# Field products: looped blocks of 10 fields, and weights loaded as whole rows and transposed on VectorE

### What is the reference?

```python
# r_inputs x: (512, 50, 32) float32, bilinear_kernel w: (50, 32, 32) float32
proj = jnp.einsum('bfe,feg->bfg', x, w)
out = proj[:, :, None, :] * x[:, None, :, :]      # (512, 50, 50, 32)
return out.reshape(512, 2500, 32)                 # 163.84 MB
```

### What does the change do?

TensorE and ScalarE work in loops over blocks of 10 fields. The first block stays in four small lots of its own; ScalarE copies each later block of x to a fixed tile, which TensorE transposes. The weights of fields 4 to 35 and 18 to 49 are loaded as 32 rows of 4 KB each, into a part of the ring that is not yet in use, on ScalarE's queue, and VectorE turns each group with one block transpose ahead of its first product. The products are cut at chunks and at multiples of 10 fields. The chunks, the ring and the stores are as they were.

```diff
-LOTS = [1, 3] + [4] * 49
-BANKS = 6
+BLOCK = 10
+FIRST = [(0, 1, 1024, 4), (1, 4, 0, 3), (4, 8, 512, 2), (8, 10, 1024, 0)]
...
-    cuts = sorted({a for a, _ in lots} | {a for a, _ in chunks} | set(range(0, FIELDS, F)) | {FIELDS})
+    cuts = sorted({a for a, _ in chunks} | {a for a, _, _, _ in FIRST} | set(range(0, FIELDS + 1, BLOCK)))
...
+    w_whole = w.rearrange("f e g -> f (e g)")
...
+        low, high = DIRECT, F - E
+        raw = ring[0:E, (RING - 2) * ROW:(RING - 2) * ROW + 2 * E * E]
...
# SyncE
-                sp.dma_start(w_fields[:, 4:F, :], w_rows[:, 4:F, :]).then_inc(w_loaded, 16)
...
# VectorE, ahead of its first product
+                dve.wait_ge(w_low_loaded, 16)
+                nc.vector.transpose(
+                    out=w_sb[:, low * E:(low + E) * E].rearrange("e (f g) -> e g f", g=E),
+                    in_=raw[:, 0:E * E].rearrange("f (e g) -> f g e", g=E)).then_inc(w_ready, 1)
+                dve.wait_ge(w_high_loaded, 16)
+                dve.wait_ge(w_ready, 1)
+                nc.vector.transpose(
+                    out=w_sb[:, high * E:(high + E) * E].rearrange("e (f g) -> e g f", g=E),
+                    in_=raw[:, E * E:2 * E * E].rearrange("f (e g) -> f g e", g=E)).then_inc(w_ready, 1)
...
# ScalarE
+                act.dma_start(w_fields[:, 0:DIRECT, :], w_rows[:, 0:DIRECT, :]).then_inc(w_head_loaded, 16)
+                act.dma_start(raw[:, 0:E * E], w_whole[low:low + E, :]).then_inc(w_low_loaded, 16)
+                act.dma_start(raw[:, E * E:2 * E * E], w_whole[high:high + E, :]).then_inc(w_high_loaded, 16)
+                for lot, (a, b, at, _) in enumerate(FIRST):
+                    act.wait_ge(transposed, lot + 1)
+                    nc.scalar.copy(xT[:, a * P:b * P], xT_ps[:, at:at + (b - a) * P]).then_inc(xT_ready, 1)
+                def copies(u):
+                    nc.scalar.copy(x_block[:, :], x_sb[:, bass.ds(u * BCOLS, BCOLS)]).then_inc(block_copied, 1)
+                    act.wait_ge(transposed, u + len(FIRST))
+                    act.wait_ge(projected, u + len(FIRST) - 1)
+                    nc.scalar.copy(xT[:, :], xT_ps[:, 0:BLOCK * P]).then_inc(xT_ready, 1)
+                act.wait_ge(x_tile_loaded, 16)
+                with act.Fori(1, BLOCKS) as u:
+                    copies(u)
+                act.wait_ge(x_loaded, 16)
+                with act.Fori(BLOCKS, TILES * BLOCKS) as u:
+                    copies(u)
...
# TensorE
+                transpose_lot(0)
+                pe.wait_ge(w_head_loaded, 16)
+                transpose_lot(1)
+                project_lot(0)
+                transpose_lot(2)
+                project_lot(1)
+                transpose_lot(3)
+                pe.wait_ge(w_ready, 2)
+                project_lot(2)
+                project_lot(3)
+                def block_step(u, k, bank_free):
+                    pe.wait_ge(block_copied, u)
+                    for f in range(BLOCK):
+                        last = nc.tensor.transpose(xT_ps[:, f * P:(f + 1) * P], x_block[:, f * E:(f + 1) * E],
+                                                   ident[:, :])
+                    last.then_inc(transposed, 1)
+                    pe.wait_ge(xT_ready, u + len(FIRST))
+                    pe.wait_ge(filled, bank_free)
+                    for f in range(BLOCK):
+                        last = project(f, k, k * BCOLS + f * E, f * E)
+                    last.then_inc(projected, 1)
+                with pe.Fori(1, BLOCKS) as k:
+                    block_step(k, k, k * DIRECT)
+                with pe.Fori(1, TILES) as t:
+                    with pe.Fori(0, BLOCKS) as k:
+                        block_step(t * BLOCKS + k, k, (t * BLOCKS + k) * BLOCK - (BLOCKS - 1) * BLOCK)
```

More of the change, by code:

```diff
@@ L123, in _ @@
                         freed += 1
-                    n = lot_of[a]
-                    dve.wait_ge(projected, n + 1)
+                    count, proj_col = place_of(a)
+                    dve.wait_ge(projected, count)
                     fields = b - a
@@ L128, in _ @@
                     x_col = (a // F) * ROW
-                    proj_col = (n % BANKS) * 512 + (a - lots[n][0]) * E
                     nc.vector.tensor_tensor(
@@ L135, in _ @@
                         .to_broadcast([P, fields, F, E]),
-                        op=ALU.mult).then_inc(filled, 1)
+                        op=ALU.mult).then_inc(filled, fields)
             @block.scalar
             def _(act):
[L140 to L148, removed]
+                act.dma_start(w_fields[:, 0:DIRECT, :], w_rows[:, 0:DIRECT, :]).then_inc(w_head_loaded, 16)
@@ L150, in _ @@
+                act.wait_ge(x_tile_loaded, 16)
[4 more added lines that the diff above has]
+                    copies(u)
             @block.tensor
             def _(pe):
[L152 to L164, removed]
-                    last.then_inc(transposed, 1)
@@ L167, in project @@
[L167 to L179, removed]
+                def project(f, bank, w_col, col):
+                    return nc.tensor.matmul(proj_ps[:, bass.ds(bank * 512 + col, E)], xT[:, f * P:(f + 1) * P],
+                                            w_sb[:, bass.ds(w_col, E)], start=True, stop=True)
@@ new lines, in transpose_lot, with project_lot @@
+                def transpose_lot(lot):
+                    a, b, at, _ = FIRST[lot]
+                    for f in range(a, b):
+                        last = nc.tensor.transpose(xT_ps[:, at + (f - a) * P:at + (f - a + 1) * P],
+                                                   x_sb[:, f * E:(f + 1) * E], ident[:, :])
+                    last.then_inc(transposed, 1)
+                def project_lot(lot):
+                    a, b, _, bank = FIRST[lot]
+                    pe.wait_ge(xT_ready, lot + 1)
+                    for f in range(a, b):
+                        last = project(f, bank, f * E, f * E)
```

35 lines of the change are left out of this document (19 added, 16 removed).

### What does the profiler show before the change?

How to read it: one execution, slowest core, us unless ns; L and a number is a source line. 1 busy time by engine, 2 the same in 40 slices (tenths; PEclk the granted TensorE clock), 3 DMA queues, 4 the chain that set the end, 5 groups by cost and what they waited for, 6 DMA issues and landing times.

```text
span 394.0 us, 1569 instructions
## 1 busy us (share of the span) xinstructions
PE 142.2 (36%) x600; PEld 110.4 (28%) x600; DVE 339.3 (86%) x78; ACT 30.1 (8%) x52; POOL 0.7 (0%) x6
## 2 busy tenths in 40 slices
PE   5995443535253434434352524422522300000000
PEld 3873323324242423233242423322422300000000
DVE  3999999999999999999999999898988989893000
ACT  3121010100001010101010010100000000000000
POOL 0000000000000000000000000000000000000000
DMA  8999999999999999999999999999999999999995
GB/s 289 415 429 435 435 429 442 433 424 442 422 453 437 438 413 434 456 421 456 404 450 450 398 456 440 409 450 427 433 444 427 433 450 404 450 444 409 444 439 231
DMA packets 7398, 167.41 MB, mean 425 GB/s; under 512 B 2272, under 2 KB 2272, under 8 KB 3040
## 3 DMA queue, kind: packets, MB, share of 16 engines
q1 hardware_dynamic: 7248, 167.31, 98.9%
q10 hardware_dynamic: 144, 0.02, 0.0%
HBM read 3.48 MB, written 163.84 MB: 425 GB/s over the span
## 4 chain that ended last, share of the span: by engine, by line
DVE 48%; DMA 32%; issue 10%; PE 1%; SPq 0%; DVEq 0%
DVE ring L130 48%; DMA out_dram<-ring 31%; DMA x_sb<-in_r_inputs_dram 1%; PE proj_ps L177 1%; PE xT_ps L163 1%; SPq L97 0%; DVEq L125 0%; DVEq L122 0%
## 5 line engine op out<-in xcount | busy, mean ns | idle before, releaser
L130 DVE TENSOR_TENSOR ring<-x_sb,proj_ps 128x6400 f32<-128x6400 f32 (+3 forms) x78 | 339.3, 4422 | 20.0 <-DMA out_dram<-ring 13.4
L177 PE MATMUL proj_ps<-w_sb,xT 32*128 32x32 f32 x400 | 94.6, 396 | 168.7 <-DVE ring L130 168.7
L177 PEld LDWEIGHTS proj_ps<-w_sb,xT 32*128 32x128 f32 x400 | 88.9, 323 | 191.0 <-issue 190.6
L163 PE MATMUL xT_ps<-ident,x_sb 128*32 128x128 f32 x200 | 51.7, 414 | 4.4 <-DMA x_sb<-in_r_inputs_dram 4.4
L148 ACT COPY xT<-xT_ps 32x512 f32<-32x512 f32 (+2 forms) x51 | 28.8, 566 | 270.1 <-PE xT_ps L163 270.1
L163 PEld LDWEIGHTS xT_ps<-ident,x_sb 128*32 128x32 f32 x200 | 21.5, 128 | 13.8 <-issue 4.4
L148 ACT ACT_TABLE_LOAD x1 | 1.3, 1283 | 1.2 <-PEq L204 1.2
L109 POOL TENSOR_SCALAR_AFFINE_SELECT ident<-ident 128x128 f32<-128x128 f32 x1 | 0.3, 292 | 0.2 <-POOL ident L107 0.2
L107 POOL MEMSET ident<- 128x128 f32 x1 | 0.2, 204 | 0.3 <-POOLq L204 0.3
L204 POOL MEMSET const-bfloat16-1.0<- 128x1 bf16 x1 | 0.1, 101 | 0.0
L204 POOL MEMSET const-uint8-127<- 128x1 uint8 x1 | 0.1, 101 | 0.0
## 6 DMA issues: line engine op xcount, KB each, us to landing
out_dram<-ring SPq DMA_DIRECT2D x13, 7200.0 KB, 35.6
out_dram<-ring SPq DMA_DIRECT2D x3, 4000.0 KB, 16.9
out_dram<-ring SPq DMA_DIRECT2D x2, 5600.0 KB, 20.7
out_dram<-ring SPq DMA_DIRECT2D x6, 1600.0 KB, 10.3
out_dram<-ring SPq DMA_DIRECT2D x4, 2400.0 KB, 12.3
out_dram<-ring SPq DMA_DIRECT2D x3, 3200.0 KB, 14.1
out_dram<-ring SPq DMA_DIRECT2D x1, 6400.0 KB, 23.0
out_dram<-ring SPq DMA_DIRECT2D x1, 4800.0 KB, 18.1
```

Source lines behind the costliest of these rows:

```text
L130: nc.vector.tensor_tensor(out=ring[:, slot * ROW:(slot + fields) * ROW].rearrange("p (i j e) -> p i j e", i=fields, e=E), in0=x_sb[:, x_co ...
L163: last = nc.tensor.transpose(xT_ps[:, half + i * P:half + (i + 1) * P], x_sb[:, (a + i) * E:(a + i + 1) * E], ident[:, :])
L177: last = nc.tensor.matmul(proj_ps[:, bank + i * E:bank + (i + 1) * E], xT[:, half + i * P:half + (i + 1) * P], w_sb[:, f * E:(f + 1) * E], ...
```

### How fast was the old version?

| | |
|---|---|
| median of the timed runs | 396.27 us |
| profiled execution, its own time | 396.05 us |
| its span | 394.0 us |
| VectorE busy | 339.3 us (86%), 78 instructions |
| TensorE busy (matmul; weight load) | 142.2 us (36%); 110.4 us (28%) |
| ScalarE busy | 30.1 us (8%) |
| DMA, mean over the span | 425 GB/s, 167.41 MB in 7398 packets, 2272 of them under 512 B |
| HBM written | 163.84 MB |

### Faster or slower?

Run time went up by 0.87%.

| | before | after |
|---|---|---|
| median | 396.11 us (395.84 to 396.47, 4 runs) | 399.5 us (399.31 to 399.92, 4 runs) |
| span of the profiled execution | 394.0 us | 398.1 us |
| first VectorE product starts | 6.12 us | 11.82 us |

The ratio is 1.0087, with a 95% interval of 1.0075 to 1.0099. The predicted time was 396.1 us with a range of 395.0 to 397.5 us; the measured time lies above the range.

A forecast was written before the change was run, and what follows sets the result against it. The prediction took output stores to bound the kernel from about 10 us on, leaving only the start to matter. It summed 396.27 + 0.5 - 0.7 = 396.1 us, range 395.0 to 397.5.

The forecast's parts named there:

- What bounds the kernel: From about 10 us on, output stores bound it: DMA share 1.00 to 1.03, near 430 GB/s, about 1.9 us a field.
- VectorE's start: At the kernel's start: first products begin at about 7.1 us instead of 6.12, behind two transposes.
- The transposes of the weights' rows: At the head of VectorE: two, 1024 elements each at the product's pace, about 1.2 us each.
- transfers of this size: Weights' rows, asked for at about 1.1 and 1.6 us, take 3.5 to 4.3 us and land at 5 to 6 us.
- The loops: On TensorE and ScalarE, which have long idle times: loops and larger blocks change nothing at the end.
- The gain from fewer small packets: In the loads: 46 fields' worth of 128-byte packets go, so loads end 1 to 1.5 us sooner.
- The loss of rate between 3 and 7 us: In the loads: DMA moved 1.41 MB where 435 GB/s would give 1.74 MB; 0.33 MB or 0.8 us lost.
- The slack: In the store queue: about 0.4 to 0.9 us, absorbing the second field's 0.5 us delay.
- The sum: Whole kernel: 396.27 + 0.5 - 0.7 = 396.1 us, no change that matters; within 0.2% given 0.42.
- a late second field: Early on VectorE: the old 0.45 us gap after the first product goes, leaving the second field 0.5 us late.
- The way to the other side: At the start: half-pace transposes or rows at 7 us; products near 8.5 us, stores starve, 397.7 us; slower given 0.28.

### Why was the prediction wrong?

- **What bounds the kernel: right.** The prediction said that the stores bound the kernel, that VectorE (1.82 us a field) is barely faster than its stores (1.9 us), and that the end follows VectorE's start if that comes too late. The changed kernel shows it: its first product starts at 11.82 us instead of 6.12, the first store is issued at 13.62 us instead of 7.97, the DMA moves nothing from 12 to 14 us and 38 GB/s at 22 to 23 us, and the last product starts 4.2 us later. One reading was loose: at 11 to 12 us the DMA of the kernel before had a share of 0.74 and 307 GB/s, so the full rate holds from 12 us on there, not from 10.
- **The step that failed: VectorE's start, forecast at about 7.1 us, was 11.82 us.** This late start, which leaves the stores without data, is the main cause of the measured 3.4 us, and two of its terms were mis-sized. The transposes of the weights' rows, which stand ahead of the first product, were put at 1.2 us each, from the pace of the products; they took 1.95 and 2.06 us, which is about 2 ns an element of a lane (1024 elements) against the product's 1.1 ns (1.82 us for 1600). And the rows, two groups of 128 KB, were put down as landing at 5 to 6 us, by the 3.5 to 4.3 us of "transfers of this size"; those were x's two halves of 400 KB. The first group landed at 6.3 us, the second at 9.95 us, 8.3 us after its issue. The second weighs more: behind a landing at 9.95 us even a transpose of 1.2 us would have put the first product at 11.1 us or later. The Trainium skill (Vector Engine (DVE) Microarchitecture Reference, section 3.8) has the transpose array sustain one element per cycle and lane. These transposes ran at about half the product's pace, and the measurement decides; no run varied their strides, so why they are slower stays open.
- **Why the rows landed late.** The prediction took a landing time from the first transfers on x's queue, while the second group of rows went on another queue, at 1.66 us, beside x's 2.46 MB of other tiles, issued at 1.65 us. With the two loads put on x's queue ahead of those tiles the second group landed 4.9 us after its issue, at 7.05 us, VectorE's first product started at 9.99 us, and the kernel took 398.72 us. About 1.8 us of the late start was the rows' place beside x's tiles; the transposes' 4 us and the first group's landing near 6 us were the rest.
- **The loops: right.** They were said to change nothing at the end. With the loops, blocks and coarser products alone, and the weights loaded as before, the kernel took 396.24 us against 396.01 us, a ratio of 1.0008 (0.9998 to 1.0018). With the rows and transposes alone, in the unrolled kernel, it took 399.89 us, a ratio of 1.0106 (1.0089 to 1.0123).
- **The gain from fewer small packets: too high.** The loads were to end 1 to 1.5 us sooner. The last of them landed at 13.06 us instead of 13.43. The trace's packet records say why: the 1472 packets of 128 bytes took 13 ns each, 1.2 us spread over 16 engines; the 64 packets of 4 KB that replaced them took 0.2 us each, 0.8 us spread; and x's packets took 0.5 us more, spread, than before. All the loads together come to 10.2 us of packet time per engine in both kernels. The loss of rate between 3 and 7 us had been blamed on the small packets; in the changed kernel, without them, the DMA still moved only 303 to 335 GB/s in each microsecond from 5 to 9 us.
- **The slack: too low.** The store queue was to absorb 0.4 to 0.9 us of a later start, a figure for which it gave no working. With two transposes of 2 us that nothing waits for put ahead of the products, and nothing else changed, the first store was issued 3.34 us later and the kernel took only 0.9 us more (396.90 us against 396.01). The loads give this cover: in the kernel before, the first store is issued at 7.97 us and its packets start at 11.47 us, behind x's. Up to the sixth store, which lands at about 30 us, 2.7 to 2.9 us of a late start are absorbed in all four kernels that start late; over the whole kernel it is about 2, since 0.6 to 1.1 us more is lost later, from a cause that stays open. It softened the loss.
- **The sum.** It adds 0.5 us for a late second field that the text has absorbed, and takes off 0.7 us without saying from what; its gain from shorter loads is 1 to 1.5 us, its slack 0.4 to 0.9. No run shows a gain of 0.7 us.
- **The way to the other side was named, and was too mild.** It had the transposes at half pace *or* the rows at 7 us, with products from 8.5 us on, and gave 397.7 us. Both happened at once, and the second group of rows came at 9.95 us. Half pace alone, two transposes of 2.4 us behind rows that land at 5 us, would by the prediction's own numbers have put the products at 9.8 us, not at 8.5.

### What carries over to other kernels?

Ahead of a stream that an engine feeds hand to mouth, anything placed at the head of that engine delays the whole stream, once the loads that cover it are done: here the first 2.7 to 2.9 us were free for the first stores and each further microsecond cost them one. Time a load from what shares the DMA engines with it when it is issued, not from its size; a small load that others wait for goes ahead of a large one on the same queue, as the 8.3 us against 4.9 us show. Count small packets by their own duration before expecting a gain from removing them.

### What was not expected of the hardware?

- A 32x1024 float32 block transpose on VectorE with 128-byte strides in and out takes 1.94 to 2.06 us, in all four kernels that have it.
- The straight-line and the looped kernels lose DMA time in different places. The page of the kernel before counts four packets of instructions on queue 8, the changed one's a single packet:

```profile
q8 instruction: 4, 0.07, 0.1%
```

```profile
q8 instruction: 1, 0.02, 0.0%
```

In the packet records each is 16 KB and takes 0.9 us. The first comes at 26.5 us in the kernel before, and there the store chunk of two fields that lands at 30.21 us takes 5.3 us after the one ahead of it, where its neighbours take 3.8 us; with the loops alone, whose first instruction packet comes at 54 us, it takes 3.8 us and is 1.7 us ahead of the kernel before. In each of the six traces the chunk under way at the first of these packets lands late, by 0.3 to 2.0 us. But the other three of the kernel before, at 112, 167 and 242 us, delay nothing: the chunks around them keep the spacing of their size (5.66, 9.46 and 17.02 us for 3, 5 and 9 fields). So that an instruction packet holds up the stores is only a guess from coincidences in time, and the later packets speak against it.

The kernel with the loops alone gives its lead back: 1.3 us ahead at 91 us, it is 0.8 us behind at 254 us. From 168 to 254 us its chunks of 9 fields land 17.2 us apart where the kernel before has 17.0. From 254 to 322 us the kernel before has 17.1 to 17.2 us too, and at the last landing 0.35 us is left between them. What slows the stores in such stretches wasn't tried and stays open.
